# Three more places for w1 slabs from the middle 32-row tile on, and two bag units turned a tile earlier

### What is the reference?

```python
# x: (512, 26, 8) indices, emb_table: (125000, 64) f32
pooled = emb_table[x].sum(axis=2)              # bags of 8 rows
feat = pooled.reshape(512, 26 * 64)            # 1664 features
for w1, b1, w2, b2 in layers:                  # hidden 1024, 1024, 512
    h = relu(feat @ w1 + b1)
    feat = relu(h @ w2 + b2 + feat)
return sigmoid(feat @ lin_w + lin_b)
```

### Which lines change?

From product 2 of tile 4 on, slabs rotate over eleven places: the eight slots, two areas in the upper half of the ring (columns 32 to 63) and the tail of `by_batch`, which tiles of 32 rows don't use. The rows of tile 4 now begin at column 0, as those of tile 5 do, and tile 5's 52 columns of rows go through columns 0 to 31 in turn. In tile 5 product 2 the lower two areas join; product 4's 13 slabs all go to w2 of layer 0. Tile 5's features lie beside those of tile 4 (columns 32 to 63 of `feat`), and its first two bag units (four chunks each) are turned into a bank of their own and copied near the end of products 2 and 4 of tile 4; of the other units all but the last are turned one ahead.

```diff
@@ -37,10 +37,13 @@
 
 BAG_UNITS, LAST_BAG_UNITS = [4, 4, 4, 1], [4, 4, 2, 1, 1, 1]
 
-
-RING, LAST_RING = 64, 64
+EARLY_UNITS = 2
+
+
+RING, LAST_RING = 64, 32
 AREA = 16
 LOADED_FIRST = 2 * FPC * LOOKUPS
+
 
 
 SLOTS = 8
@@ -68,7 +71,7 @@
         self.last = t == LAST
         self.bag_units = LAST_BAG_UNITS if self.last else BAG_UNITS
 
-        self.late = self.m == TILES[t - 1] // 2 == P // 4
+        self.late = t >= LAST - 1
 
     def h_blocks(self, n):
         share = HIDDENS[n] // self.side
@@ -175,7 +178,7 @@
     chunks, held, at = [], [0] * RING, 0
     index = 0
     for tile in ALL:
-        if tile.last:
+        if tile.t >= LAST - 1:
             at = 0
         for k in range(FC):
             limit = LAST_RING if tile.last else RING
@@ -218,14 +221,27 @@
 USE = {use: i for i, use in enumerate(USES)}
 
 
+AREAS = [SLOTS + a for a in range(RING // AREA)]
+EARLY_AREAS, LATE_AREAS = AREAS[LAST_RING // AREA:], AREAS[:LAST_RING // AREA]
+SPARE = SLOTS + len(AREAS)
+IN_W2 = SPARE + 1
+
+
 def lay_out_homes():
-    areas = [SLOTS + a for a in range(RING // AREA)]
-    w2 = SLOTS + len(areas)
-    inner = USE[LAST, 1, ALL[LAST].f_order()[0][0]]
-    ring = [(inner + i) % SLOTS for i in range(SLOTS)]
-    ends = areas[LAST_RING // AREA:] + ring + areas[:LAST_RING // AREA]
-    ends += [w2 + i for i in range(len(USES) - inner - len(ends))]
-    return [i % SLOTS for i in range(inner)] + ends
+
+
+    free, homes = list(range(SLOTS)), []
+    for i, (t, n, k) in enumerate(USES):
+        if i == USE[LAST - 1, 1, ALL[LAST - 1].f_order()[0][0]]:
+            free = EARLY_AREAS + [SPARE] + free
+        if i == USE[LAST, 1, ALL[LAST].f_order()[0][0]]:
+            free = free + LATE_AREAS
+        if t == LAST and n == 2:
+            homes.append(IN_W2 + ALL[t].f_order().index(next(o for o in ALL[t].f_order() if o[0] == k)))
+        else:
+            homes.append(free.pop(0))
+            free.append(homes[-1])
+    return homes
 
 
 HOMES = lay_out_homes()
@@ -285,7 +301,11 @@
         sums = {2: consts[:, HALVES:HALVES + P // 2], 4: consts[:, QUARTERS:QUARTERS + P // 4]}
 
         def feat_of(tile):
-            return feat_all[:, :, 0:tile.m]
+            begin = tile.m if tile.last else 0
+            return feat_all[:, :, begin:begin + tile.m]
+
+        def bag_bank(tile, u):
+            return early_bags if tile.last and u < EARLY_UNITS else turned[u % 2]
 
         def residual_of(tile):
 
@@ -294,20 +314,20 @@
         def slab_at(slot, width):
             if slot < SLOTS:
                 return slots[slot][:, 0:width]
-            area = slot - SLOTS
-            if area < RING // AREA:
+            if slot in AREAS:
+                area = slot - SLOTS
                 return rows[:, area * AREA * DIM:area * AREA * DIM + width]
-            at = area - RING // AREA
-            if at < 2:
-                return w2[0][:, at, 0:width]
-            at -= 2
-            return w2[0][:, 2 + at // 3, at % 3 * 512:at % 3 * 512 + width]
+            if slot == SPARE:
+                return by_batch[:, QUADS * QUAD - max(HIDDENS):QUADS * QUAD - max(HIDDENS) + width]
+            at = slot - IN_W2
+            return w2[0][:, at // 3, at % 3 * 512:at % 3 * 512 + width]
 
         def bank(name):
             return ctx.enter_context(nc.psum_tensor(name, [P, 512], F32))
 
         acc = [bank(f"acc{i}") for i in range(QUADS)]
         turned = [bank(f"turned{i}") for i in range(2)]
+        early_bags = bank("early_bags")
         lin_ps = bank("lin_ps")
 
         first_idx_in = sem("first_idx_in")
@@ -346,11 +366,17 @@
                 if before:
 
                     sp.wait_ge(slabs_used, before)
-                if SLOTS <= slot < SLOTS + RING // AREA:
+                if slot in EARLY_AREAS and not before:
+
+                    sp.wait_ge(rows_added, LAST * FC)
+                elif slot in LATE_AREAS:
 
                     area = (slot - SLOTS) * AREA
                     sp.wait_ge(rows_added, max(HELD[area:area + AREA]))
-                elif slot >= SLOTS + RING // AREA and not before:
+                elif slot == SPARE and not before:
+
+                    sp.wait_ge(lin_done, LAST - 1)
+                elif slot >= IN_W2:
 
                     sp.wait_ge(bank_done, banks_before(LAST, 2))
                 sp.dma_start(slab_at(slot, HIDDENS[n]), w1_d[n][k * P:(k + 1) * P, :]).then_inc(slab_in[slot], 16)
@@ -431,7 +457,7 @@
 
                 act.wait_ge(bags_turned, bag_units_before(tile.t) + u + 1)
                 nc.scalar.activation(feat_of(tile)[:, begin:begin + count],
-                                     turned[u % 2][:, 0:count * tile.m].rearrange("p (k b) -> p k b", k=count),
+                                     bag_bank(tile, u)[:, 0:count * tile.m].rearrange("p (k b) -> p k b", k=count),
                                      ACT.Copy).then_inc(bags_copied, 1)
 
             def copy_bank(tile, p, s):
@@ -482,10 +508,12 @@
             act.wait_ge(small_in, 64)
             for tile in ALL:
                 t, m = tile.t, tile.m
-                for u in range(len(tile.bag_units)):
+                for u in range(EARLY_UNITS if tile.last else 0, len(tile.bag_units)):
                     copy_bags(tile, u)
                 for p in range(2 * LAYERS):
                     n, blocks = p // 2, tile.blocks_of(p)
+                    if t == LAST - 1 and p in (2, 4):
+                        copy_bags(ALL[LAST], p // 2 - 1)
                     if p % 2 and tile.small and not tile.last:
                         add_bias(tile, n)
                     copy_first = tile.last and p == 2 * LAYERS - 1
@@ -521,8 +549,11 @@
                 if u >= 2:
 
                     pe.wait_ge(bags_copied, unit - 1)
+                elif u and tile.last:
+
+                    pe.wait_ge(bags_copied, unit)
                 for i in range(count):
-                    out, bag = turned[u % 2][:, i * m:(i + 1) * m], bags[:, begin + i, :]
+                    out, bag = bag_bank(tile, u)[:, i * m:(i + 1) * m], bags[:, begin + i, :]
                     if tile.small:
 
                         last = nc.tensor.matmul(out, bag, sums[tile.side], start=True, stop=True)
@@ -576,9 +607,10 @@
                     k, unit = order[at]
                     if at == 0 or unit != order[at - 1][1]:
                         if p == 0:
-                            if not tile.late or unit == 0:
+                            early, ahead = (EARLY_UNITS if tile.last else 0), len(tile.bag_units) - tile.last
+                            if unit >= early and (not tile.late or unit in (0, ahead)):
                                 turn_bags(tile, unit)
-                            if tile.late and unit + 1 < len(tile.bag_units):
+                            if tile.late and early <= unit + 1 < ahead:
                                 turn_bags(tile, unit + 1)
 
                             pe.wait_ge(bags_copied, bag_units_before(t) + unit + 1)
@@ -621,6 +653,8 @@
                         last.then_inc(bank_done, 1)
                     elif p % 2 == 0 and s == before:
                         last.then_inc(slabs_used, 1)
+                    if t == LAST - 1 and p in (2, 4) and (at, s) == (len(order) - 5, before):
+                        turn_bags(ALL[LAST], p // 2 - 1)
                     if i == turns_at:
                         turn(tile, p, 0)
                     elif turns_at is not None and s > 1 and at - (len(order) - tile.bankwise(p)) == (
```

### Where does the old version spend its time?

The page is one execution under the profiler, slowest core; times in us unless marked ns, Lnnn a source line. Parts: engine busy times, 40 slices in busy tenths (PEclk is TensorE's granted clock), DMA queues, the critical chain, the costliest instruction groups (busy, mean ns, idle before and its releaser), DMA issues.

```text
span 1101.4 us, 9574 instructions
## 1 busy us (share of the span) xinstructions
PE 575.7 (52%) x3845; PEld 319.2 (29%) x3845; DVE 128.5 (12%) x153; ACT 137.5 (12%) x420; POOL 785.4 (71%) x836
## 2 busy tenths in 40 slices
PE   0003003006999803003899930201699989986887
PEld 0001001002546401001445610100254654454465
DVE  0101001010012110100020211001020220111011
ACT  0000000000212300000112200000121222221311
POOL 6777777777777777777777777777777777767700
PEclk9998556557999956556899975655799999998799
DMA  9933113113264523112352631311324555578784
GB/s 362 392 113 103 27 26 102 27 26 100 65 182 120 174 62 101 28 26 64 84 170 56 226 103 26 103 26 26 122 84 141 175 187 178 188 276 327 259 347 162
DMA packets 63585, 147.80 MB, mean 134 GB/s; under 512 B 17447, under 2 KB 17590, under 8 KB 63542
## 3 DMA queue, kind: packets, MB, share of 16 engines
q1 hardware_dynamic: 34300, 102.84, 25.9%
q0 software_dynamic: 26624, 27.32, 12.2%
q10 hardware_dynamic: 2618, 17.04, 4.0%
HBM read 147.13 MB, written 0.00 MB: 134 GB/s over the span
## 4 chain that ended last, share of the span: by engine, by line
POOL 62%; issue 20%; PE 11%; DMA 5%; ACT 1%; DVE 0%; SPq 0%; DVEq 0%; ACTq 0%
POOL rows L372 62%; PE acc L600 8%; DMA slot<-w 4%; PE turned L542 1%; DMA w_sb<-w 1%; PE turned L528 0%; PE acc L561 0%; ACT by_batch L441 0%; DMA rows<-table,idx_all 0%; ACT feat L478 0%; PE lin_ps L647 0%; ACT hidden L449 0%; DMA idx_all<-idx 0%; DVE feat L396 0%; DVE bags L388 0%
## 5 line engine op out<-in xcount | busy, mean ns | idle before, releaser
L372 POOL DMA_INDIRECT rows<-table,idx_all x832 | 785.2, 944 | 260.5 <-issue 252.4
L600 PE MATMUL acc<-slot,feat 128*32 128x128 f32 (+4 forms) x1636 | 261.5, 387 | 29.0 <-DMA slot<-w 16.4
L530 PE MATMUL turned<-consts,bags 128*128 128x128 f32 x39 | 10.5, 406 | 475.4 <-DVE bags L388 475.4
L600 PE MATMUL acc<-w_sb,hidden 128*128 128x416 f32 (+3 forms) x1280 | 243.3, 450 | 8.4 <-ACT hidden L454 5.2
L600 PEld LDWEIGHTS acc<-slot,feat 128*32 128x32 f32 (+2 forms) x1636 | 137.7, 147 | 130.8 <-issue 85.4
L388 DVE TENSOR_REDUCE bags<-rows 128x128 f32<-128x1024 f32 (+2 forms) x78 | 95.7, 1251 | 566.7 <-DMA rows<-table,idx_all 557.4
L600 PEld LDWEIGHTS acc<-w_sb,hidden 128*32 128x32 f32 (+2 forms) x1280 | 118.9, 149 | 104.2 <-issue 80.6
L530 PEld LDWEIGHTS turned<-consts,bags 128*128 128x128 f32 x39 | 6.4, 198 | 483.3 <-DVE bags L388 396.2
L396 DVE TENSOR_TENSOR feat<-turned,feat 128x384 f32<-128x384 f32 (+4 forms) x72 | 32.2, 447 | 386.4 <-PE turned L542 352.9
L433 ACT ACTIVATE feat<-turned 128x512 f32<-128x512 f32 (+4 forms) x26 | 10.0, 384 | 510.3 <-PE turned L530 472.1
L441 ACT ACTIVATE by_batch<-acc 128x416 f32<-128x416 f32 (+4 forms) x88 | 39.5, 449 | 205.3 <-PE acc L600 205.3
(11 more groups left out here) (17 smaller groups left out, 45.4 us busy)
## 6 DMA issues: line engine op xcount, KB each, us to landing
slot<-w SPq DMA_DIRECT2D x151, 512.0 KB, 6.3
slot<-w SPq DMA_DIRECT2D x65, 256.0 KB, 4.0
w_sb<-w ACTq DMA_DIRECT2D x2, 6656.0 KB, 39.4
rows<-table,idx_all POOLq DMA_INDIRECT x832, 2.5
w_sb<-w ACTq DMA_DIRECT2D x1, 3328.0 KB, 61.0
w_sb<-w SPq DMA_DIRECT2D x13, 256.0 KB, 8.8
rows<-w SPq DMA_DIRECT2D x4, 512.0 KB, 9.3
w_sb<-w SPq DMA_DIRECT2D x1, 512.0 KB, 8.2
```

The source lines that it names most:

```text
L372: nc.gpsimd.indirect_dma_start(rows[:, (chunk.begin + g) * DIM:(chunk.begin + g + 1) * DIM], None, table_d, bass.IndirectOffsetOnAxis(ap=i ...
L530: last = nc.tensor.transpose(out, bag, ident)
L600: last = nc.tensor.matmul(acc[s][j * m:(j + 1) * m, 0:blocks[s].width], source[:, k], weights[:, column:column + blocks[s].width], start=a ...
```

### How long did it take before?

| what | us |
|---|---|
| time, median of 3 (lowest, highest) | 1109.78 (1108.19, 1110.62) |
| time of the profiled execution | 1103.46 |
| its span | 1101.4 |
| GpSimd busy, span | 785.4 |
| TensorE busy, span | 575.7 |
| last gather of tile 3 starts (chain) | 910.99 |
| tile 4, first matmul of its product 0 | 981.88 |
| tile 5, first matmul of its product 0 | 1048.94 |
| TensorE's first bag turns in tile 5 (chain) | 1.02 |
| TensorE waits for slots, 982 to 1006 | 3.2 |
| the same, 1006 to 1022 | 6.0 |
| the same, 1022 to 1049 | 3.7 |
| the same, 1049 to 1063 | 0.6 |

### Faster or slower?

The edit saved 1.2% of the run time.

| | before | changed |
|---|---|---|
| median of 6 runs, us | 1108.99 | 1095.01 |
| lowest, highest | 1105.12, 1110.62 | 1090.98, 1098.68 |
| time of the profiled execution | 1103.46 | 1094.47 |
| its span | 1101.4 | 1092.4 |
| tile 4, first matmul, to tile 5, first matmul | 67.1 | 60.1 |

The ratio is 0.9877, 95% interval 0.9849 to 0.9905: faster by 14 us, give or take 3. The pair of traces differs by 9.0 us, since the profiled run of before lies 5.5 us under its median and that of after 0.5 us under its own. Up to the first matmul of tile 4 the changed kernel is 1.2 us later (983.01 against 981.81), so the two tiles at the end account for 10.2 us of the pair.

A forecast was written before the change was run, and what follows sets the result against it. Slabs of w1 were taken to hold up TensorE in the last two 32-row tiles. Savings of 12.0 and about 2 us, less about 1 for early turns, gave 13; remaining waits left 12: 1098.0 us, range 1093.0 to 1104.0.

The forecast's parts named there:

- The main cause: In the two 32-row tiles at the end, TensorE is held up by w1 slabs; eleven places instead of eight shorten this.
- the middle tile will run like the last one, 7.1 + 4.9 = 12.0 us: Middle 32-row tile, first bank of product 0 to first bank of product 4: with eleven places 12.0 us less.
- some waits stay, about 1 us: Transfers with fewer pauses come nearer to their own rate, so some waits stay, taking back about 1 us.
- the last tile's product 0 saves 2 us, and the early turns cost 1 in the middle tile: Last tile's product 0 loses two bag turns and some slab waits, about 2 us; those turns cost about 1 in middle tile.
- rows cap the saving near 1049: Last tile: final bag reduced at about 1047 at the earliest, product 0 ending not before about 1049; saving capped near 13 us.
- half the ring costs no stop: Gathers into half the ring: chunk 8 is issued about 40 us after chunk 0, whose reduction is long done; no stop.
- the feared way to a slower kernel: Middle tile: gathers or early turns wait for late reductions and hold TensorE and ScalarE, for about 1114 us; slower 0.04.

### Why was the prediction right, and where its steps were not?

The forecast was 12 us less (1098.0, with 1093.0 to 1104.0); measured were 14 us less, give or take 3. The main cause was the one named, and the total was near. The parts were not: the places were put too high and the early turns too low, and that these two errors partly cancel is luck.

**The main cause: TensorE waits less for slabs in the middle 32-row tile.** With all of the change but the early turns the kernel already took 1100.31 us against 1109.52, a ratio of 0.9908 (0.9873 to 0.9943); with the early turns alone it took 1108.17, a ratio of 0.9988 (0.9965 to 1.0011), and with tile 4's rows moved to column 0 of the ring alone 1109.66, a ratio of 1.0014. Three kernels with eight slots (the one before, the early turns alone, the moved rows alone) took 67.1, 69.6 and 68.9 us for that tile in their traces, three with eleven places (the change, the change without early turns, the change with GpSimd's stop put back) 60.1, 59.1 and 57.7: a mean of 68.5 against 59.0, 9.6 us less before rounding. The mechanism is that forecast: during product 1, which uses no slabs, the queue fills the free places and stops. With eight places the transfers nearly stop for 4 us around the start of product 2 (90 GB/s); with eleven they run on (384 GB/s). Before and after (columns: stretch, length, TensorE busy us, granted clock, DMA share, GB/s):

```profile
1006.00:1010.00 4.00, 4.00 (x123) 1.00 0.34 90
```

```profile
1006.00:1010.00 4.00, 4.00 (x87) 1.00 1.02 384
```

From product 2 on the same stretch of work looks like this before and after (the first row has all engines, TensorE first):

```profile
1005.00:1024.30 19.30, 13.31 (x277) 8.32 (x269) 2.42 (x7) 2.05 (x8) 14.46 (x16) 0.75 0.80 272
```

```profile
1008.00:1022.00 14.00, 12.25 (x276) 0.88 1.02 361
```

The matmuls are the same but for one, TensorE's idle time is 1.8 us instead of 6.0, and the transfers run at 361 GB/s instead of 272.

**Step "the middle tile will run like the last one, 7.1 + 4.9 = 12.0 us": too large.** The forecast took the last tile of the kernel before as template for the middle one. In the profiled pair the two stretches fell by 4.2 and 2.9 us, 7.1 together. Here are both stretches, first for tile 4 and tile 5 before, then for tile 4 after:

```profile
997.42:1024.34 26.92, 20.55 (x383) 0.76 0.86 304
1062.64:1082.45 19.81, 17.46 (x383) 0.93 1.03 401
1024.34:1039.13 14.79, 11.02 (x237) 0.96 0.60 189
1082.45:1092.34 9.89, 9.81 (x236) 0.97 0.31 110
```

```profile
999.47:1022.16 22.69, 20.57 (x391) 0.82 1.02 369
1022.16:1034.08 11.92, 10.98 (x244) 1.00 0.63 186
```

Of the 12.0 us, 7.7 were TensorE's idle time and 4.3 its busy time. The idle time fell by 7.1 us, nearly as forecast; the busy time didn't fall at all. The last tile was no fair template for it: in the first stretch it had a granted clock of 0.93 where the middle one had 0.76, and that isn't bought by places. (In the second stretch the clocks were 0.96 and 0.97, and why the template was 1.2 us less busy there stays open.) Over the three traces of each kind the whole tile fell by 9.6 us: 6.4 of it idle time of TensorE (15.3, 15.7 and 16.7 us with eight slots, 9.3, 10.4 and 8.8 with eleven places), and 3.2 busy time, for nearly the same matmuls at a mean granted clock of 0.87 instead of 0.81, nearer to the upper of its two levels, 2.4 GHz. The forecast had this part hidden in its template and didn't name it. The Trainium skill, "TensorE: Matmul & The Clock Gate", section "What's actually happening", says that the clock follows how busy the engine has been lately. The rows here agree: before the change TensorE was busy for 3.1 of the 8 us from 1010 to 1018, and its clock was 0.50 from 1018 to 1024.

**Step "some waits stay, about 1 us": near where the change acts, but larger waits lie outside it.** In tile 4's products 2 to 5 the waits for slabs fell from 9.7 us to 1.5. In all, from tile 4 on, they fell from 15.5 us to 8.5, and most of what is left is in two places that the forecast didn't look at. The first is tile 4's product 0, with 4.2 us (3.2 before). It comes ahead of the first new place, and the queue had run empty before it in the same way, while TensorE was at the end of tile 3 and the start of tile 4 (the changed kernel):

```profile
981.00:987.00 6.00, 5.67 (x122) 1.00 0.14 32
```

The second is tile 5, with 2.7 us (2.6 before), and there the transfers have no pause left:

```profile
1040.00:1060.00 20.00, 17.16 (x391) 1.00 1.03 401
```

A slab issued in this stretch shows 14.08 us from issue to landing in the chain of waits, and from the first bank of product 0 to the end tile 5 takes 39 us before and after. So what is left in tile 5 is bytes, and what is left in tile 4's product 0 looks like places again, which no run tested. With half of each slab's bytes left out of both tiles, the changed kernel's waits for slabs fell to 1.2 us and its time to 1087.81. The Trainium skill, "HBM Reference", section "Specifications (TRN2)", gives about 425 GB/s for a core that streams alone; the saturated stretches here come close, with 397 to 407 after the change.

**Step "the last tile's product 0 saves 2 us, and the early turns cost 1 in the middle tile": more came of it.** In the profiled pair product 0 took 10.2 us instead of 13.4, 3.2 less, at a granted clock of 1.00 in both: 2.2 us less busy and 1.0 less idle.

```profile
1048.94:1062.31 13.37, 11.14 (x251) 1.00 0.75 290
```

```profile
1043.19:1053.38 10.19, 8.91 (x235) 1.00 1.03 402
```

With the places but without the early turns it took 15.8 us. That is more than before the change because of the clock: nearly the same matmuls (250) kept TensorE busy for 13.9 us at 0.78. What the early turns are worth beside the places is 5.3 us by medians (1100.31 against 1095.01) and 3.4 by the two ratios to the kernel before, but the intervals overlap, and how much of it is the clock stays open; forecast was 1 us net. On eight slots they are worth nothing that can be measured in the time of the kernel.

**Step "rows cap the saving near 1049": the limit is real, but did not bind.** The forecast said that the last gathers let product 0 of the last tile end no earlier than about 1049. The last bag was reduced at 1046.05, where 1047 was forecast; product 0 ended at 1053.38 because of slabs. With half the slabs' bytes the cap did show: last bag at 1047.35, product 0 done and its first turn at 1049.83. In the kernel before, the same halving saved only 11 us; GpSimd's stop grew to 9.5 us there, and rows stood in the chain. With whole slabs the moved rows of tile 4 are worth nothing that can be told: alone they moved nothing (1.0014, 0.9994 to 1.0034), and putting the stop back into the changed kernel cost 1.5 us by medians, within the noise, and left 13 of the 14 us.

**Step "half the ring costs no stop": right.** GpSimd waited 1.2 us in all for VectorE, 0.3 at most at a time, so the feared way to a slower kernel, gathers or early turns that wait for late reductions, did not come: TensorE waited 0.7 us in all for bags in front of the early turns.

### What carries over to other kernels?

Where a stream of weights is consumed in bursts, with stretches between that use none, the buffer has to hold what the queue can move in the pause; look for stretches where the DMA engines fall idle while the next burst will wait, and give buffers there first, out of memory that is dead at that time. Look at every burst: here one was left out, and its waits stayed. If another stretch of the same kernel is taken as template for the gain, compare its granted clock too, and split the difference into idle and busy time; here the idle part of the forecast came true and the busy part did not. And before trusting the sum, ask which resource stands next: here gathers lay a few microseconds behind the slabs, and with half the slabs' bytes they set the pace.

### What did the runs show of the hardware?

The granted clock was higher where the pauses were shorter (0.87 against 0.81 over the middle tile, three traces of each kind), and with it a third of what the places gave there was busy time (3.2 of 9.6 us). The clock also makes single traces poor witnesses for 2 or 3 us: the last tile, with the same matmuls but for 16, had TensorE busy for 41.2 us at 1.00 and 46.4 us at 0.90. Runs of one kernel spread by 10 us and more: the kernel before ran from 1103.35 to 1115.38 us in 17 runs of one session, so a pair of traces can say where time went but not how much. In the last tile, where transfers had no pause, they ran at 397 to 407 GB/s with more places and at 398 to 410 with fewer: places fill pauses, they don't raise the rate.
